# One unit in eight turned by VectorE blocks and DMA through DRAM instead of TensorE, in an attention layer on 8 cores

**Profile.** The page is one execution under the profiler, slowest core; times in us unless marked ns, Lnnn a source line. Parts: engine busy times, 40 slices in busy tenths (PEclk is TensorE's granted clock), DMA queues, the critical chain, the costliest instruction groups (busy, mean ns, idle before and its releaser), DMA issues.

```text
span 232.2 us, 5577 instructions; the slowest of 8 cores (231.0 to 232.2 us)
## 1 busy us (share of the span) xinstructions
PE 225.9 (97%) x2048; PEld 182.0 (78%) x2048; DVE 195.2 (84%) x352; ACT 186.9 (81%) x342; POOL 100.1 (43%) x91
## 2 busy tenths in 40 slices
PE   7799999999999999999999999999999999999994
PEld 7687899988877787778877787777877788777883
DVE  2779983659889998999989989899898998989952
ACT  2267320469999999999999999999999999999970
POOL 2123699971279208759700294992000001505060
PEclk9999999999999999999999999999999999999999
DMA  6994499989430200020337954002230000133011
GB/s 131 270 329 151 100 249 241 220 224 220 90 50 0 93 0 3 7 89 1 97 59 162 204 99 112 3 3 42 46 52 3 0 4 2 25 46 70 5 25 45
DMA packets 32567, 20.73 MB, mean 89 GB/s; under 512 B 24662, under 2 KB 28252, under 8 KB 32540
## 3 DMA queue, kind: packets, MB, share of 16 engines
q1 hardware_dynamic: 30572, 15.13, 29.0%
q0 software_dynamic: 1968, 5.25, 8.2%
HBM read 9.31 MB, written 1.57 MB: 47 GB/s over the span
## 4 chain that ended last, share of the span: by engine, by line
PE 94%; DMA 3%; SPq 1%; DVE 0%; issue 0%; ACT 0%; DVEq 0%
PE ps_t L955 38%; PE ps_s L929 19%; PE ps_o L979 18%; PE ps_s L883 7%; DMA w_raw<-in_L_gnn_Wk 3%; PE ps_o L883 3%; PE ps_t L912 3%; PE ps_o L912 3%; PE ps_s L991 2%; PE ps_s L895 1%; SPq L331 1%; PE ps_t L850 1%; DVE x_res L807 0%; PE ps_o L850 0%; ACT wk L515 0%
## 5 line engine op out<-in xcount | busy, mean ns | idle before, releaser
L747 DVE CUSTOM_DVE_ANT_0 prob<-ps_s,mask 128x1024 f32<-128x1024 f32 x96 | 115.3, 1213 | 5.7 <-PE ps_s L929 5.7
L575 ACT ACTIVATE prob<-prob,nmax 128x1024 f32<-128x1024 f32 x96 | 111.1, 1166 | 10.9 <-DVE nmax L747 10.9
L955 PEld LDWEIGHTS ps_t<-ident,prob 128*128 128x128 f32 x768 | 86.6, 141 | 15.8 <-ACT prob L575 8.2
L955 PE MATMUL ps_t<-ident,prob 128*128 128x128 f32 x768 | 97.0, 274 | 0.0
L587 ACT COPY pT<-ps_t 128x512 f32<-128x512 f32 x120 | 65.4, 591 | 7.8 <-PE ps_t L955 7.8
L929 PE MATMUL ps_s<-ks,qs 96*128 96x512 f32 x192 | 62.4, 425 | 0.0
L761 DVE COPY pT<-ps_t 128x512 f32<-128x512 f32 x72 | 49.7, 690 | 13.2 <-PE ps_t L955 10.7
L979 PE MATMUL ps_o<-pT,v 128*32 128x256 f32 x704 | 42.5, 382 | 0.1
L488 POOL TENSOR_SCALAR mask<-adj_t 128x1024 f32<-128x1024 f32 x6 | 21.8, 3640 | 34.7 <-DVE nmax L747 28.1
L979 PEld LDWEIGHTS ps_o<-pT,v 128*32 128x32 f32 x704 | 20.8, 109 | 19.2 <-issue 4.4
L929 PEld LDWEIGHTS ps_s<-ks,qs 96*128 96x128 f32 x192 | 30.8, 190 | 2.3
(11 more groups left out here) (75 smaller groups left out, 161.6 us busy)
## 6 DMA issues: line engine op xcount, KB each, us to landing
ks<-k_stage SPq DMA_DIRECT2D x36, 128.0 KB, 4.5
adj_t<-in_adj POOLq DMA_DIRECT2D x6, 512.0 KB, 3.8
qs<-xb SPq DMA_DIRECT2D x12, 192.0 KB, 3.7
qs<-xb POOLq DMA_DIRECT2D x24, 64.0 KB, 4.0
x_res<-in_x SPq DMA_DIRECT2D x36, 32.0 KB, 2.2
out<-x_res SPq DMA_DIRECT2D x36, 32.0 KB, 1.7
mask<-in_adj SPq DMA_DIRECT2D x2, 512.0 KB, 8.7
xb<-in_x SPq DMA_DIRECT2D x4, 192.0 KB, 3.6
```

What stands on the lines that cost most here:

```text
L575: nc.scalar.activation(p[:], p[:], ACT.Exp, bias=nmax[pair % 2][:, s, h:h + 1], scale=-1.0, accum_out=rsum[pair % 2][:, h % GH, h // GH, s ...
L747: nc.vector.tensor_tensor_reduce(out=prob[u % P_SLOTS][:], in0=ps_s[:, b:b + 2, :], in1=mask[t % (2 * PAIR)][:].rearrange("p (a n) -> p a ...
L955: last = nc.tensor.transpose(ps_t[T_BANK[u, half]][:, 0, P * k:P * (k + 1)], prob[u % P_SLOTS][:, cols], ident[:])
```

**Timings so far.**

| | before |
|---|---|
| time, median of 3 runs | 234.1 us |
| profiled execution, slowest core: its span | 232.2 us |
| PE busy | 225.9 us (97%) |
| VectorE (DVE) busy | 195.2 us (84%) |
| ScalarE (ACT) busy | 186.9 us (81%) |
| Pool busy | 100.1 us (43%) |
| granted TensorE clock, all stages | 0.9 or more of full speed |
| chain that ended last | PE 94% |
| chain, by line | transposes `ps_t` L955 38%, scores `ps_s` L929 19%, values `ps_o` L979 18% |

**Reference program.**

```python
h = jnp.maximum(_layernorm(x, axis=-1), 0.0)          # x: (8, 1024, 384)
q, k, v = (split_heads(h @ W + b) for W, b in ...)    # 12 heads of 32
scores = einsum('bhqd,bhkd->bhqk', q, k) / sqrt(32) + beta * adj     # adj: (8, 1024, 1024)
probs = softmax(where(adj > 0, scores, -9e15), axis=-1)
out = x + einsum('bhqk,bhkd->bhqd', probs, v)         # heads put together again
```

**Patch.** Of every group of eight units, unit 1 is no longer transposed by TensorE. VectorE transposes its 32x32 blocks from `prob` into `blocks`, four DMAs write them to the DRAM tensor `turned` in 128-byte runs at the transposed place, and four DMAs read them back into `pT` in runs of 4 KB, all on SP's queue. The layout of `pT` becomes query tile first. Of the remaining fourteen halves of a group VectorE moves five and ScalarE nine, and the order of all engines is written once for a group. The inverted sums also go through DRAM (four writes and one read a batch in place of sixteen copies). Pool's queue takes two more of the residual loads and one more of the output stores; the masks are made in place, in two halves, with a small scratch in place of `adj_t`. Each mask is loaded into its own buffer once that is free.

```diff
+SPILLED = 1
+DVE_HALVES = ((2, 1), (4, 0), (4, 1), (5, 0), (7, 1))
...
+def spilled(u):
+
+    return u % GROUP_UNITS == SPILLED
+
+
+def by_dve(u, half):
+
+    return (u % GROUP_UNITS, half) in DVE_HALVES
+
+
+TURNED = [(u, half) for u in range(UNITS) for half in range(2) if not spilled(u)]
...
-            pT = [sb(f"pT{i}", [P, NT, PAIR, P], units) for i in range(T_SLOTS)]
-
-        pT = pT[:4] + pT[-1:] + pT[4:-1]
+            pT = [sb(f"pT{i}", [P, PAIR, NT, P], units) for i in range(T_SLOTS)]
+
+        turned = nc.dram_tensor("turned", (HD, GH * NT, P), fp32, kind="Internal").ap()
+        sums = nc.dram_tensor("sums", (GH, HD, GH, NG, PAIR), fp32, kind="Internal").ap()
...
+            def spill_blocks(n):
+                sp.wait_ge(blocks_done, n + 1)
+                if n > 0:
+                    sp.wait_ge(fill_ld, DMA * GH * n)
+                for b in range(GH):
+                    sp.dma_start(turned[:, :, HD * b:HD * (b + 1)],
+                                 blocks[HD * b:HD * (b + 1), :].rearrange("i (a j) -> i a j", j=HD)).then_inc(spill_st, DMA)
+
+            def fill_turned(n):
+
+                slot, s = turned_to(GROUP_UNITS * n + SPILLED)
+                sp.wait_ge(spill_st, DMA * GH * (n + 1))
+                if n < 2:
+                    for j in range(GH):
+                        sp.wait_ge(st_k[0][j], STACKED)
+                else:
+                    sp.wait_ge(pv_done, n - 1)
+                for c in range(GH):
+                    sp.dma_start(pT[slot][HD * c:HD * (c + 1), s].rearrange("i k n -> i (k n)"),
+                                 turned[:, NT * c:NT * (c + 1), :].rearrange("i k n -> i (k n)")).then_inc(fill_ld, DMA)
+
+            def spill_and_fill(n):
+                spill_blocks(n)
+                fill_turned(n)
+
+            sp.wait_ge(kq_lo, EARLY_BLOCKS)
             for j in range(GH):
                 stack_q0(sp, KC - 1, j)
+            spill_blocks(0)
+            stack_k(KC - 1, 0)
+            stack_k(KC - 1, 1)
+            fill_turned(0)
+            stack_k(KC - 1, 2)
+            stack_k(KC - 1, 3)
...
+            def write_sums(i):
 
                 here = slice(0, BATCHES[i][1] - BATCHES[i][0])
                 sp.wait_ge(ri_done, i + 1)
                 if i >= 2:
                     sp.wait_ge(o_scaled, BATCHES[i - 2][1])
...
+                if i >= 1:
+                    sp.wait_ge(r_ld, DMA * i)
+                for b in range(GH):
+                    sp.dma_start(sums[:, :, b, here].rearrange("j r g s -> r j (g s)"),
+                                 rinv[i % 2][HD * b:HD * (b + 1), :, here].rearrange("r j g s -> r j (g s)")).then_inc(r_st, DMA)
+
+            def read_sums(i):
+
+                here = slice(0, BATCHES[i][1] - BATCHES[i][0])
+                sp.wait_ge(r_st, DMA * GH * (i + 1))
+                sp.dma_start(r_block[i % 2][:, :, here].rearrange("p b g s -> p b (g s)"),
+                             sums[:, :, :, here].rearrange("j r b g s -> (j r) b (g s)")).then_inc(r_ld, DMA)
...
+            spill_and_fill(1)
+            load_x_res(sp, 0, xr_ld[0])
+            spill_and_fill(2)
+            spill_and_fill(3)
+            write_sums(0)
+            read_sums(0)
+            spill_and_fill(4)
             for j in range(GH):
                 sp.wait_ge(qk_done, PAIR_UNITS + PAIR * (H - GH + j + 1))
                 if j == 0:
                     sp.wait_ge(late_lo, KC)
                 stack_q1(j)
...
+                if j == 1:
+                    spill_blocks(5)
+            fill_turned(5)
+            store(sp, 0, out_st)
+            spill_and_fill(6)
+            write_sums(1)
+            read_sums(1)
+            spill_and_fill(7)
             store(sp, 1, out_st)
...
+            spill_and_fill(8)
+            spill_and_fill(9)
+            write_sums(2)
+            read_sums(2)
+            spill_and_fill(10)
+            write_sums(PAIRS - 1)
+            spill_blocks(11)
+            read_sums(PAIRS - 1)
+            fill_turned(11)
...
+                if i > 0:
+                    load_x_res(pool, i, xr_ld[i])
+                if i == PAIRS - 1:
...
             for t in range(DVE_MASKS, NT):
                 m = mask[t % (2 * PAIR)]
...
+                pool.wait_ge(adj_ld[t % PAIR], DMA * (t // PAIR))
+                for half in range(NHALF):
+                    cols, parts = slice(CW * half, CW * (half + 1)), 5 * (t - DVE_MASKS) + 3 * half
...
+                    nc.gpsimd.tensor_scalar(m_tmp[:], m[:, cols], 0.0, MASKED, ALU.is_le, ALU.mult).then_inc(m_part, 1)
...
+                    nc.gpsimd.tensor_scalar(m[:, cols], m[:, cols], nbeta[:, 0:1], None, ALU.mult).then_inc(m_part, 1)
...
+                    nc.gpsimd.tensor_tensor(m[:, cols], m[:, cols], m_tmp[:], ALU.add).then_inc(m_done if half else m_part, 1)
                 if t == DVE_MASKS:
                     finish_late()
                 if t + 1 >= 2 * PAIR:
 
                     for i in range(ADD_FROM[t + 1 - 2 * PAIR], ADD_FROM[t + 2 - 2 * PAIR]):
                         add_x(i)
+                        if i == PAIRS - 2:
+                            store(pool, i, out_p)
+                if t % PAIR and t + 1 < NT:
+                    load_adj(t + 1)
+                    load_adj(t + 2)
...
+            for n in range(GROUPS):
+                u = GROUP_UNITS * n
+                exponentials(u + 5)
+                move(u + 3, 1)
+                exponentials(u + 6)
+                exponentials(u + 7)
+                exponentials_of(u + 8)
+                if n == 0:
+                    stage_full(EARLY_BLOCKS + 2)
+                move(u + 5, 1)
+                move(u + 6, 0)
+                move(u + 6, 1)
+                move(u + 7, 0)
+                exponentials_of(u + 9)
+                move(u + 8, 0)
+                exponentials_of(u + 10)
+                move(u + 8, 1)
+                exponentials_of(u + 11)
+                move(u + 10, 0)
+                exponentials_of(u + 12)
+                move(u + 11, 0)
...
+            def turn_probs(u):
+                n = u // GROUP_UNITS
+                dve.wait_ge(exp_done, u + 1)
+                if n > 0:
+                    dve.wait_ge(spill_st, DMA * GH * n)
+                nc.vector.transpose(blocks[:].rearrange("p (c k j) -> p c k j", c=GH, k=NT),
+                                    prob[u % P_SLOTS][:].rearrange("p (k c i) -> p c k i", c=GH, i=HD)).then_inc(blocks_done, 1)
...
+            for u in range(4):
                 masked_max(u)
-                move(u - 3)
-                masked_max(u + 1)
-                move(u - 1)
-                masked_max(u + 2)
-                n = finished(q)
-                if n is not None:
-                    turn_blocks(n)
-                masked_max(u + 3)
-                move(u)
+            for n in range(GROUPS):
+                u = GROUP_UNITS * n
+                turn_probs(u + SPILLED)
+                masked_max(u + 4)
+                masked_max(u + 5)
+                move_pt(u + 2, 1)
+                masked_max(u + 6)
+                masked_max(u + 7)
                 for i, (_, stop) in enumerate(BATCHES):
-                    if finished(q + 2) == stop - 1:
+                    if n == stop:
                         invert_sums(i)
...
+                move_pt(u + 4, 0)
+                masked_max_of(u + 8)
+                if 0 < n <= BLOCKED:
+                    turn_blocks(n - 1)
+                move_pt(u + 4, 1)
+                if n > BLOCKED:
+                    move_o()
+                move_pt(u + 5, 0)
+                masked_max_of(u + 9)
+                masked_max_of(u + 10)
+                move_pt(u + 7, 1)
+                masked_max_of(u + 11)
...
+                for dve, moved in ((True, moved_by_dve), (False, moved_by_act)):
+                    pe.wait_ge(moved, last_move(units, half, dve))
+                pe.wait_ge(fill_ld, DMA * GH * ((units + GROUP_UNITS - 1 - SPILLED) // GROUP_UNITS))
...
+            scores(2)
+            project_v(NT - 1)
+            for n in range(GROUPS):
+                u = GROUP_UNITS * n
+                scores(u + 3)
+                if n == 0:
+                    late_queries(0)
+                    turn_probs(0, 0)
+                scores(u + 4)
+                turn_probs(u, 1)
+                if n == 0:
+                    late_queries(1)
                 else:
...
+                    weigh_values(n - 1, 0)
+                scores(u + 5)
+                turn_probs(u + 2, 0)
+                turn_probs(u + 2, 1)
+                turn_probs(u + 3, 0)
+                scores(u + 6)
+                scores(u + 7)
+                turn_probs(u + 3, 1)
+                turn_probs(u + 4, 0)
+                turn_probs(u + 4, 1)
+                scores_of(u + 8)
+                if n == 0:
+                    late_queries(2)
                 else:
-                    weigh_values(*visit(q))
-                turn(u - 3, 0)
```

(25 more changed lines are left out.)

**Forecast.** TensorE was taken to bound the kernel between about 48 and 220 us, with VectorE the next limit. Some eleven and a half groups at 0.4 us less gave 4.5 us, minus 0.5 to 1 us for late trips: 230.0 us, between 226 and 238.

**Outcome.** Slower: a run takes 6.6% more time than it did.

The changed kernel took 249.9 us (median of 4 runs, 248.37 to 252.5) beside 233.91 us for the kernel before: a ratio of 1.0656, 95% interval 1.0614 to 1.0697, some 15 us. In the profiled execution the cores' spans lie between 236.7 and 246.2 us, where the cores of the kernel before lay between 231.0 and 232.2 us; the time is that of the slowest core.

The account below looks back on a forecast made before the run.

Parts of the forecast that it names:

- The lighter group: Groups of eight units, TensorE losing one unit's transposes: 14.3 to 14.4 us each instead of 14.76, 4.5 us gained over all.
- The length of a trip: Unit 1's way through DRAM, four writes and four reads with their landings: perhaps 11 to 13 us, just inside a group.
- its deadline: The DMA trip must end about one group after the block transpose, where the values are weighed.
- the price of late trips: Trips slip several microseconds beside stack copies and stores on SP's queue; 0.5 to 1 us taken off in all.
- The strongest way to the other side: Trips outlast a group, TensorE waits about 0.8 us at each first visit to the values: 239 us; slower had chance 0.30.

**Why the prediction was wrong.**

It forecast 230.0 us (226 to 238), a gain of 4 us with a chance of 0.61; the kernel took 249.9 us.

**The lighter group: right, and larger than forecast.** It took 0.92 us of transposes from each of TensorE's groups, added 0.5 us to VectorE's, named VectorE as the next limit, and expected 14.3 to 14.4 us a group. Undisturbed groups took 14.07 us against 14.76 before, with VectorE busy in 14.9 of 15 us. TensorE was still busy in all of it, so that VectorE is the limit isn't shown. The block transpose of 1024 columns took 1.24 us, estimated at 1.2.

**The length of a trip: about right, its deadline not.** It was put at 11 to 13 us, just inside a group of 14.3 to 14.4. A trip is four writes to DRAM and four reads back. On the slowest core those with little beside them had landed 10.6 to 11.4 us after the end of the block transpose. But TensorE came to the values 12.5 us after it, and in the last group 9.5. A spare of 1 to 2 us was treated as if it were room for several microseconds of delay.

**The step that failed: the price of late trips, "0.5 to 1 us in all, since the weighing has some room".** It is 17 us. With ten of the twelve trips left out and every other instruction of the engines kept, the kernel took 232.6 us instead of 249.9 (ratios to the kernel before of 0.994 and 1.066). That is the main cause: reads back from DRAM that came late to the values, TensorE idle in front of them, and its clock at half for some microseconds after. The step erred in three ways.

- It counted SP's queue, and left out what else moves. On the slowest core the third trip's four reads were issued within a microsecond of 1 MB of mask loads on Pool's queue and took 6.4 us to land; with those loads left out they took 3.0 us on the same core and the wait was gone. At the sixth trip, reads issued some 3.5 us late behind query copies met the next 1 MB and took 8.3 us; TensorE idled 6.64 us. With those mask loads merely held back until the reads had landed, the reads took 3.3 us on the same core, with the query copies and stores still around them, and the wait was 2.75 us. The Trainium skill, "DMA: Bandwidth & Descriptors", section "Issuing engines are not separate DMA queues", says that transfers started by different engines run on the same 16 DMA engines and interleave; these traces agree, with 8.3 us against 3.3. The change itself set the collision: both mask loads of a pair now start when the pair of query tiles two before them is done, which is where a group's reads go out, and the residual loads went to Pool's queue.
- It priced a late trip at its lateness. After the wait of 6.64 us the granted clock was 0.50 (1.2 of 2.4 GHz) for 4 us in which TensorE was busy throughout, and one visit to the values, 32 matmuls, took 3.64 us instead of 1.93. That group took 24.9 us, 10.8 over its pace. TensorE's two waits, 1.15 us for the query copies and 6.64 us for the trip, make 7.8 of them; the slow clock, and what else followed the waits, make the other 3. The Trainium skill, "TensorE: Matmul & The Clock Gate", section "What's actually happening", describes the slow clock as the default that activity releases; this trace agrees, with 0.50 from 150 to 154 us and 1.00 from 156 to 160, TensorE being busy throughout.
- It took one core for all. The eight cores spanned 236.7 to 246.2 us, where they had kept within 1.2 us of each other before, and the slowest one is the time.

**The strongest way to the other side** was named as trips longer than a group, 0.8 us at each, 239 us. The kernel failed by trips, but not at each of them: on the slowest core eight of the eleven intervals between row minima eight units apart were 13.9 to 14.8 us, and the other three 18.7, 18.3 and 25.0 us. The closest run to a trip by itself (mask loads and twenty-four stores left out, reads back ahead of copies, all trips made) took 238.9 us, and four of its groups in a row kept 14.07 us.

**How the rest divides.** The 22 us lost between the first and the last block transpose of the slowest core are 4.0 us in the third trip's group, 10.8 in the sixth's, and about 7 in the first two, where the trip waits behind copies of the opening and some of the opening's own work remains (the kernel before spent 1.6 us over its pace there). A last wait of 2.8 us stands before the final values, and the 128 matmuls behind it took 5.37 us instead of 3.70. In whole-kernel times, the mask loads account for some 4 us (246.3 us without them), and those loads, the copies' place and the stores together for 11 us (238.9). Some 5 to 6 us lie between that and the kernel without ten of the trips. On the slowest core of the kernel that took 238.9 us the last trip cost 5.1 us: it had 9.5 us from the end of its block transpose to the last visit to the values, where that core's quickest trip landed after 10.4, so TensorE waited 3.83 us and then ran 4.98 us of matmuls instead of 3.70. The rest is left to the other trips and the residual loads on Pool's queue beside them; these weren't told apart.

**What to carry to other kernels.**

Work sent through DRAM has a deadline: write down, for each trip, when it can start, when its data is wanted, and every transfer of any queue that will be on its way then. A trip that just fits alone is late whenever anything meets it, and an engine that was full can pay for the wait twice, when its clock falls too. The last trip of a kernel has nothing behind it to hide in. Moving one transfer out of the way on an in-order queue moves what stands behind it: look at the trace before a null result is taken as a verdict on the cause.

**What was not expected of the hardware.**

- Four reads of 128 KB in 4 KB rows landed in 2.4 to 3.0 us with little beside them, in 8.3 us beside 1 MB of mask rows, query copies and stores, and in 3.3 us beside the last two alone.
- With ten trips left out, one wait in the first group still cost much of the steady gain: on core 0, after 3.75 us, the granted clock was 0.50 for 4 us; on two cores that waited 2.83 and 3.02 us it stayed at 1.00. Those two spanned 226.6 us, the others 229.4 to 230.5.
- The 128x1024 transpose of 32x32 blocks from and to SBUF took 1.24 us, the 128x256 one from PSUM 0.45 us.
